# A decoder layer: memory products as three half-precision passes, with the halves made by ScalarE and GpSimd

## The diff under test

The memory products take float16 operands. The memory matrix with its norm column is split once, at the start, into a high half (ScalarE) and a low half (VectorE). GpSimd writes the sum of exp and relu part back into the float32 buffer; ScalarE copies it to float16 (the high half, `sigma_hi`), after the relu of the next stage; GpSimd subtracts that from the sum (the low half, `sigma_lo`), and then makes the next sum. Each product of a chunk is then three matmuls: high by high, high by low, low by high. The halves fill the storage of the earlier four float32 buffers.

```diff
--- before.py
+++ after.py
@@ -31,6 +31,7 @@
 QK_S = 16.0
 T_S = 256.0
 U_S = 16.0
+M_S = 64.0
 
 
 def wait(eng, sem, value):
@@ -149,7 +150,8 @@
         sq = sb("a_sq", [P, 4, S])
         eq = sb("a_eq", [P, 2, S])
         rq = sb("a_rq", [P, 2, S])
-        mem = sb("a_mem", [P, 2, DKV + 1])
+        mem_hi = sb("a_mem_hi", [P, 2, DKV + 1], F16)
+        mem_lo = sb("a_mem_lo", [P, 2, DKV + 1], F16)
         ones = sb("a_ones", [P, DH])
         maxima = sb("a_max", [P, 2, 4, NS])
         mrow = sb("a_mrow", [16, 2, P], F16)
@@ -190,6 +192,9 @@
         k_out = sem("a_k_out")
         eq_done = sem("a_eq_done")
         sq_done = sem("a_sq_done")
+        sum_done = sem("a_sum_done")
+        sq_hi_done = sem("a_sq_hi_done")
+        mem_halves = sem("a_mem_halves")
         stacked = [sem(f"a_stacked{i}") for i in range(2)]
         ms_in = [sem(f"a_ms_in{i}") for i in range(2)]
         s2_filled = sem("a_s2_filled")
@@ -227,6 +232,9 @@
             return flat[:, n % 2 * ND * W_CHUNK:(n % 2 + 1) * ND * W_CHUNK].rearrange("p (k e) -> p k e", k=ND)
 
         mixed = eq[:, 0, :]
+        mem = xs[:, :, :].bitcast(F32)
+        sq_hi = sq[:, 0:2, :].bitcast(F16).rearrange("p a (c s) -> p (a c) s", c=2)
+        sq_lo = sq[:, 2:4, :].bitcast(F16).rearrange("p a (c s) -> p (a c) s", c=2)
         halves_of = [xs[:, :, :], rq[:, :, :].bitcast(F16)]
         kf = sq[0:NHC, :, :].rearrange("p a s -> p (a s)")[:, 0:K_W]
         k_hi = qs[0:NHC, 16:20, :].rearrange("p a s -> p (a s)")[:, 0:K_W]
@@ -350,17 +358,18 @@
                     add_mixed(NG - 1, b * FILLS)
                 if has_prev and has_next:
                     norm_scale(b + 1)
+                def sigma_lo(t):
+                    pool.wait_ge(sq_hi_done, b * 8 + t + 1)
+                    nc.gpsimd.tensor_tensor(sq_lo[:, t % 4, :], eq[:, t % 2, :], sq_hi[:, t % 4, :], ALU.subtract).then_inc(sq_done, 1)
+
                 for t in range(8):
-                    n = b * 8 + t
-                    pool.wait_ge(elu_step, n + 1)
-
-                    if t >= 4:
-                        pool.wait_ge(filled, b * FILLS + AT[f"am{t // 2 - 2}"])
-                    elif has_prev:
-                        pool.wait_ge(filled, b * FILLS - (FILLS - AT[f"am{t // 2 + 2}"]))
-                    nc.gpsimd.tensor_tensor(sq[:, t % 4, :], eq[:, t % 2, :], rq[:, t % 2, :], ALU.add).then_inc(sq_done, 1)
+                    if t > 0:
+                        sigma_lo(t - 1)
+                    pool.wait_ge(elu_step, b * 8 + t + 1)
+                    nc.gpsimd.tensor_tensor(eq[:, t % 2, :], eq[:, t % 2, :], rq[:, t % 2, :], ALU.add).then_inc(sum_done, 1)
                     if t == 2 and has_next and not has_prev:
                         norm_scale(b + 1)
+                sigma_lo(7)
 
                 for g in range(NG):
                     if g > 1:
@@ -385,7 +394,7 @@
         @block.tensor
         def _(pe):
             pe.wait_ge(const_in, 16 * 2)
-            pe.wait_ge(mem_in, 16 * 4)
+            pe.wait_ge(mem_halves, 2)
             pe.wait_ge(ready, 3)
 
             def fill(f):
@@ -423,8 +432,8 @@
                         pe.wait_ge(sq_done, b * 8 + 2 * qq + 2)
                     bank = fill(f)
                     for c in range(2):
-                        m = nc.tensor.matmul(bank[:, 0:DKV + 1], sq[:, (2 * qq + c) % 4, st * P:(st + 1) * P], mem[:, c, :],
-                                             start=(c == 0), stop=(c == 1))
+                        k, rows = (2 * qq + c) % 4, slice(st * P, (st + 1) * P)
+                        m = three(bank[:, 0:DKV + 1], sq_hi[:, k, rows], sq_lo[:, k, rows], mem_hi[:, c, :], mem_lo[:, c, :], c == 0, c == 1)
                     m.then_inc(filled, 1)
 
                 def max_rows(g):
@@ -563,6 +572,9 @@
                 act.wait_ge(w_in[n], 16)
                 nc.scalar.activation(w_hi[:, :, w_columns(n)], w_raw(n), ACT.Copy, scale=W_S).then_inc(w_hi_done, 1)
 
+            act.wait_ge(mem_in, 16 * 4)
+            nc.scalar.activation(mem_hi[:, :, :], mem[:, :, 0:DKV + 1], ACT.Copy, scale=M_S).then_inc(mem_halves, 1)
+
             def xn_hi(n, halves, st):
 
                 act.wait_ge(norm_done, n * NS + st + 1)
@@ -575,8 +587,19 @@
 
             def batch(b, has_prev, has_next):
                 f = Count(b * FILLS)
+
+                def sigma_hi(t):
+                    act.wait_ge(sum_done, b * 8 + t + 1)
+                    if t >= 4:
+                        act.wait_ge(filled, b * FILLS + AT[f"am{t // 2 - 2}"])
+                    elif has_prev:
+                        act.wait_ge(filled, b * FILLS - (FILLS - AT[f"am{t // 2 + 2}"]))
+                    nc.scalar.activation(sq_hi[:, t % 4, :], eq[:, t % 2, :], ACT.Copy).then_inc(sq_hi_done, 1)
+
                 for at, stage in enumerate(PROJ):
                     f.n += len(side_jobs(stage))
+                    if stage == "v0":
+                        sigma_hi(7)
                     if not has_prev and at % 2 == 0 and at // 2 + 2 < len(CHUNKS):
                         weights_hi(at // 2 + 2)
                     if stage[0] in "kq":
@@ -596,6 +619,8 @@
                             wait(act, sq_done, b * 8 + t - 1)
                             nc.scalar.activation(eq[:, t % 2, :], bank, ACT.Exp, scale=1.0 / (XN_S * W_S))
                             nc.scalar.activation(rq[:, t % 2, :], bank, ACT.Relu, scale=1.0 / (XN_S * W_S)).then_inc(eq_done, 1)
+                            if t > 0:
+                                sigma_hi(t - 1)
                 def copy_weighted(g):
 
                     act.wait_ge(av_tick, b * 32 + 4 * g + 4)
@@ -679,6 +704,9 @@
                 nc.vector.scalar_tensor_tensor(out=halves[:, 1, :], in0=xin[:, st, :], scalar=XN_S, in1=halves[:, 0, :],
                                                op0=ALU.mult, op1=ALU.subtract).then_inc(xn_lo_done, 1)
 
+            dve.wait_ge(mem_halves, 1)
+            nc.vector.scalar_tensor_tensor(out=mem_lo[:, :, :], in0=mem[:, :, 0:DKV + 1], scalar=M_S, in1=mem_hi[:, :, :],
+                                           op0=ALU.mult, op1=ALU.subtract).then_inc(mem_halves, 1)
             for st in range(NS):
                 bn(0, st)
             for st in range(NS):
```

## The computation

```python
q = x @ Wq.T                                   # x is (16, 512, 1024), normalised
...
sigma_q = jax.nn.elu(q.reshape(b, s, N_QUERY, D_KV))            # D_KV = 256, N_QUERY = 4
a_mem = sigma_q @ memory / (sigma_q @ memory_norm)
a_mem = a_mem.reshape(b, s, N_QUERY * N_HEAD, D_HEAD)
w = jax.nn.sigmoid(memory_weight)
out = a_dot * (1.0 - w) + a_mem * w
```

## Baseline

| | before |
|---|---|
| time, median of 3 runs | 6685.72 us (6682.32 to 6686.45) |
| the profiled execution's own time | 6689.75 us |
| its span | 6687.9 us |
| TensorE busy (matmul) | 6495.5 us, 97% |
| VectorE busy | 5307.9 us, 79% |
| GpSimd busy | 3564.0 us, 53% |
| ScalarE busy | 2847.7 us, 43% |
| mean granted TensorE clock | 0.994 of full speed |

### One profiled run, no edit

How to read it: one execution, slowest core, us unless ns; L and a number is a source line. 1 busy time by engine, 2 the same in 40 slices (tenths; PEclk the granted TensorE clock), 3 DMA queues, 4 the chain that set the end, 5 groups by cost and what they waited for, 6 DMA issues and landing times. The chain is left out here.

```text
span 6687.9 us, 99343 instructions
## 1 busy us (share of the span) xinstructions
PE 6495.5 (97%) x34052; PEld 2959.5 (44%) x34052; DVE 5307.9 (79%) x6956; ACT 2847.7 (43%) x3697; POOL 3564.0 (53%) x1883
## 2 busy tenths in 40 slices
PE   7999999999999999999799999999999999999899
PEld 3434444434444434444344444444444444444344
DVE  6667766667766667666699999999999999998787
ACT  3344433444433444334544444444444444444111
POOL 2455444455444555444566676667667666766000
PEclk9999999999999999999899999999999999999999
DMA  4221122221122221122122222222222222222677
GB/s 119 75 66 44 47 70 75 73 67 36 51 74 75 71 66 39 50 75 62 62 78 75 86 79 72 84 81 79 75 86 79 74 82 83 80 72 78 149 185 175
DMA packets 416793, 526.31 MB, mean 79 GB/s; under 512 B 232240, under 2 KB 333104, under 8 KB 416368
## 3 DMA queue, kind: packets, MB, share of 16 engines
q1 hardware_dynamic: 416368, 520.36, 27.3%
HBM read 305.30 MB, written 147.29 MB: 68 GB/s over the span
## 5 line engine op out<-in xcount | busy, mean ns | idle before, releaser
L377 POOL TENSOR_TENSOR a_base<-a_base,a_probs 128x1024 f32<-128x1024 f32 x512 | 1220.6, 2418 | 664.2 <-PE a_ps L511 601.0
L1035 POOL TENSOR_TENSOR c_z<-c_z 128x1024 f32<-128x1024 f32 (+1 forms) x512 | 1096.5, 2142 | 847.7 <-DVE c_z L1310 827.4
L703 DVE TENSOR_REDUCE a_max<-a_ps 128x1 f32<-128x512 f32 x2048 | 1329.3, 685 | 176.9 <-PE a_ps L417 173.6
L1098 PE MATMUL c_y<-c_u_hi,c_toe 128*128 128x512 f16 x3584 | 1359.9, 379 | 7.2 <-DVE c_z L1310 4.7
L1099 PE MATMUL c_y<-c_u_lo,c_toe 128*128 128x512 f16 x3584 | 1359.6, 379 | 0.0
L1100 PE MATMUL c_y<-c_u_hi,c_toe 128*128 128x512 f16 x3584 | 1359.6, 379 | 0.0
L622 ACT ACTIVATE a_probs<-a_score 128x1024 f32<-128x1024 f32 x768 | 772.7, 1024 | 458.4 <-PE a_score L499 427.6
L1310 DVE TENSOR_TENSOR c_z<-c_y,c_cT 128x512 f32<-128x512 f32 x1024 | 678.9, 681 | 180.1 <-PE c_y L1100 175.4
L1189 ACT ACTIVATE c_u_hi<-c_u 128x1024 f16<-128x1024 f32 x512 | 539.9, 1054 | 600.8 <-DVE c_u L1284 591.4
L417 PE MATMUL a_ps<-a_ks,a_qs 96*128 96x512 f16 x2048 | 747.8, 383 | 30.8 <-issue 28.6
L1302 DVE TENSOR_TENSOR c_u_lo<-c_u,c_u_hi 128x1024 f16<-128x1024 f32 x512 | 759.7, 1493 | 3.0 <-ACT c_u_hi L1189 3.0
(11 more groups left out here) (152 smaller groups left out, 9793.5 us busy)
## 6 DMA issues: line engine op xcount, KB each, us to landing
c_toe<-toeplitz_halves SPq DMA_DIRECT2D x64, 704.0 KB, 5.8
a_xin<-in_x SPq DMA_DIRECT2D x64, 512.0 KB, 5.4
a_xres<-in_x SPq DMA_DIRECT2D x16, 2048.0 KB, 9.4
a_qs<-a_qk_hi SPq DMA_DIRECT2D x512, 64.0 KB, 2.0
x_rows<-a_xres SPq DMA_DIRECT2D x16, 2048.0 KB, 6.8
c_xr<-x_rows SPq DMA_DIRECT2D x64, 512.0 KB, 7.1
c_cT<-in_ctx_T SPq DMA_DIRECT2D x64, 512.0 KB, 3.7
c_cr<-in_ctx SPq DMA_DIRECT2D x64, 512.0 KB, 5.2
```

Source lines behind the costliest of these rows:

```text
L377: nc.gpsimd.tensor_tensor(base[:, g % 2, heads, :], base[:, g % 2, heads, :], block_of(g, t)[:, heads, :], ALU.add).then_inc(added, 1)
L703: nc.vector.reduce_max(maxima[:, g % 2, chunk, c:c + 1], bank[:, :], AX_X).then_inc(freed, 1)
L1035: nc.gpsimd.tensor_tensor(zz[:, :, 0:width], zz[:, :, 0:width], zz[:, :, width:2 * width], ALU.add).then_inc(tree_step, 1)
L1098: nc.tensor.matmul(out[:, :], w_hi, hi[:, cols], start=first, stop=False, skip_group_check=True)
```

## Forecast, written ahead of the run

TensorE was taken to bound the attention phase: 6686 us before, less 54 us saved on products, plus 131 us for 32 stalls, gives 6763 us; a few us for splitting the matrix make 6765 us, range 6738 to 6795 us.

## Measured

Change in run time: +2.2%.

The changed kernel takes 6834.66 us (median of 4 runs, 6824.26 to 6843.88), the kernel before beside it 6686.09 us (6682.32 to 6689.44). The ratio is 1.0221, with a 95% interval of 1.0205 to 1.0236: 149 us slower. The prediction had said 6765 us.

A forecast was written before the change was run, and what follows sets the result against it.

The forecast's parts named there:

- 6686 - 54 + 131 = 6763 us: Whole kernel: time before, less 54 us saved on memory products, plus 131 us of TensorE stalls; splitting may add a few us.
- nothing behind the waits gives time back: Attention phase, behind the two stalls per batch: no time is regained, as TensorE is the busy engine there.
- The waits: TensorE at the heads of q5 and q7: two stalls in 16 batches, 32 times 4.1 us, 131 us.
- The copy: ScalarE, behind the relu of q4: a 512-column copy takes 0.53 us, half of 1.05 us for 1024 columns.
- The hand-overs: Between engines in the chain before q5: two or three bring its end from 1105.8 to about 1106.0.
- The subtraction: GpSimd, behind the copy: 1.47 us if it costs what its sum does, ending at 1105.8.
- The saving: Memory products: six float16 matmuls take about 0.66 us instead of 0.87, saving 0.21 us in each of 256, 54 us.
- The place and number of the waits: Heads of q5 (needs q3's halves) and q7 (needs q5's): two stalls in each of 16 batches, 32 in all.
- the order on ScalarE: ScalarE makes q3's high half only after q4's relu, which follows TensorE's last matmul of q4; the same for q5 and q6.
- that side: Heads of q5 and q7: halves ready in time, no stalls, only the saving left, 6632 us; faster by over 0.2%: chance 0.05.

## Afterwards

### Why the prediction was wrong

**The main cause.** The change made the kernel 149 us slower because TensorE, the busy engine, has to wait at the head of two stages of each batch for halves that ScalarE and GpSimd make too late, because each such wait also costs clock behind it, and because two smaller waits a batch come with them. With ScalarE's copy moved ahead of its wait for the next stage, and nothing else changed, the kernel took 6644.48 us, against 6834.66 us of the changed kernel and 6690.19 us of the kernel before beside it. In the profiled executions that moves the end of the attention phase by 195.8 us (3455.7 to 3259.9).

**Where the 195.8 us lie.** The waits themselves are 32 times 3.7 us, 118 us. The half clock after them is about 50 us, by the run in which spare matmuls filled the waits and left their length alone (profiled span 50.4 us shorter, clock 0.993 instead of 0.985; the medians differ by 40 us). Half of the 107 us that TensorE worked at half clock behind the waits, 53 us, says the same. TensorE's waits for score maxima are 22.6 us of idle time, 26 us by the distance between the starts of its matmuls, and neither the kernel before nor the run with the early copy has them. Together these are 194 us. Against them stand 43 us of saving: 194 less 43 is 151 us, and the attention phase ended 152.7 us later than in the kernel before. By the medians the change cost 149 us.

**The step that failed** is the sum "6686 - 54 + 131 = 6763 us": the time before, less what cheaper products save, plus 32 waits. It took a wait to cost its own length. The prediction also said that nothing behind the waits gives time back. That was right, but it asked only for gains. Behind the waits time is lost:

- The clock. In the changed kernel it was at 0.50 from the middle of the wait until up to 5 us into the work behind it, and 512-column passes then started 0.42 us apart instead of 0.22. This term was missing: about 50 us.
- The elu step of VectorE. It took 1.38 us instead of 0.42 where GpSimd's subtraction ran beside it, and TensorE then waited 0.8 and 0.6 us in stages q6 and v0 for maxima that came late. This term was missing too: 23 us of idle time, 26 us of later starts. The run with the early copy has the same subtractions at other moments, a mean elu step of 422 ns and no such waits, so the cost is one of timing. In q6 the slower elu step is the whole of it: it starts 2.6 us behind the last projection pass of q5 with and without the change, and only its end, and the maximum behind it, come 1.0 us later. With ScalarE's copy first behind its wait for the next stage the elu step was at 422 ns, and 12.6 us of waits for maxima remained for another reason: there the copy held up ScalarE's work ahead of the elu step.

**The two terms that were there** were both a little large.

- The waits. Forecast 4.1 us each, measured 3.7 us, so 118 and not 131 us. The copy ended 0.52 us after the relu (0.53 forecast), as it took 0.64 us but started 0.12 us before the relu's end. The hand-overs came to 0.2 us, as forecast. The subtraction took 1.15 us (1.47 forecast, from the sum, which has a float32 result), and that is nearly the whole difference.
- The saving. Forecast 54 us, measured 43 us. With the early copy the distance from product to product in q5 and q7 went from 2.38 to 2.18 us, so that each product gave its 0.2 us. In the last group of the softmax part the four products gave 0.4 us a batch together instead of 0.8: one step stayed at 5.42 us and two went from 2.84 to 2.72 us. That TensorE waits for other engines there is argued, not tested. The first product of q4 stands just ahead of a wait for a transfer that was there before, so that its saving should go into that wait; this is argued too. Eight products of q5 and q7 and three of q4 at 0.2 us, in 16 batches, give about 36 us, and 16 times 0.4 us give 6: 42 of the 43 us.

**What was right.** The place and number of the waits (32 of them, each 3.6 or 3.7 us between the starts of TensorE's matmuls), the order on ScalarE that causes them, and that a kernel without them would be faster: the forecast for that side was 6632 us, and the run with the early copy took 6644 us.

### What to carry to other kernels

A wait put into the busiest engine costs its length and then what the engine loses in clock afterwards: here 3.7 us of wait brought another 1.2 to 1.6 us (40 to 50 us over 32 waits). When work is moved to engines that are half idle, look at the place of each new instruction in that engine's program order: the same copy, made ahead of ScalarE's wait for the next stage instead of at the end of its work for that stage, was worth 190 us, and made the difference between 0.65% faster and 2.2% slower. Where a wait can't be avoided, check in the trace which clock the engine has behind it.

### What the runs showed of the hardware

Work without use made a kernel faster: 16 spare matmuls in each wait held TensorE at 2.4 GHz and saved 40 us in the medians (6834.66 to 6795.17 us). With ScalarE's copy made first behind its wait, TensorE's waits were 2.3 us, and the clock was still lost after 20 of 32. In the kernel before, waits of 1.3 to 3.2 us stand in q4 in 14 of its 16 batches, and only three stretches below full clock appear between 100 and 3200 us, at waits of 2.6 to 3.2 us. So the length of a wait alone doesn't decide it; what does was not tried.

VectorE's elu step, float32, 128 by 512 elements on SBUF and with one tile as input, went from 0.42 to 1.38 us when GpSimd's subtraction of two SBUF tiles started, mostly, 0.05 us ahead of it. It is not slowed in proportion but held: all 80 such steps of the changed kernel ended 0.28 or 0.29 us after the subtraction did, and the subtraction beside them took 1.15 us (median), as it did in the run with ScalarE's copy moved ahead, where only one of 128 elu steps met it. The Trainium skill, in "GPSIMD Engine Reference", section "Key points", says that GpSimd shares its SBUF interfaces with VectorE and contends with VectorE instructions that are in a two-port mode or have two SBUF inputs. The traces agree that the two engines contend; in which mode the elu step ran they don't show.
